# Recurrence of a selective-scan block: decays in two PSUM banks, GpSimd makes every scan input, output banks shared

## What was changed

The decays go to PSUM banks 3 and 6 in turn, so the decays of tile n wait for the scan of tile n-2. The relu half of softplus stays in its PSUM bank until the step size is made. GpSimd makes all twelve scan inputs, and delta*u of chunks 1 and 2 as well; ScalarE makes all four copies of B. B's spread has one bank, C's two, and the outputs of chunks 0 and 1 share one bank; the spreads are issued at other places. The declarations of signals and a helper for views are left out of the diff.

```diff
 assert all(SHIFTS - n <= 1 for n in FOLDED) and DIRECT == list(range(DIRECT[0], DIRECT[-1] + 1))
-DVE_IN = (1,)
-DVE_COPY = (1,)
 LAG = 10
...
         uc, uu, sz, delta, dab, du = (by_chunk() for _ in range(6))
-        DA, HS = 4, 6
-        dA = [part(SG * T).rearrange("p (x n) -> p x n", n=SEQ) for _ in range(DA)]
+        HS = 6
         hs = [part(SG * T) for _ in range(HS)]
...
         XS, DT = [B[1], B[2], B[3]], [B[6], B[0], B[7]]
-        BC = [B[5], B[1], B[6], B[0], B[7], B[5], B[1], B[6]]
-        YS = [B[2], B[3], B[4]]
+        BS, CS = B[5], [B[1], B[0]]
+        DA = [B[3], B[6]]
+        YS = [B[2][:, 0:T], B[2][:, T:2 * T], B[4][:, 0:T]]
...
+                bank_ = CS[g % 2] if part_ else BS
                 for j in range(SG):
                     s = part_ * STATE + g * SG + j
-                    ins = mm(BC[2 * g + part_][:, j * T:(j + 1) * T], pick[:, s:s + 1].broadcast_to([HALF, P]),
-                             bcT[:, :])
+                    ins = mm(bank_[:, j * T:(j + 1) * T], pick[:, s:s + 1].broadcast_to([HALF, P]), bcT[:, :])
                 ins.then_inc((b_mm, c_mm)[part_], 1)
...
                         pe.wait_ge(hc_ready, TILES + 1)
-                    ins = mm(YS[c][:, 0:T], ident, hs[n % HS][:, j * T:(j + 1) * T], g == 0 and j == 0,
-                             g == GROUPS - 1 and j == SG - 1)
+                    ins = mm(YS[c], ident, hs[n % HS][:, j * T:(j + 1) * T], g == 0 and j == 0 and c != 1,
+                             n in (TILES - 2, TILES - 1) and j == SG - 1)
                 ins.then_inc(y_sum, 1)
             spread(0, 0)
             spread(0, 1)
-            pe.wait_ge(relu_done, CH)
+            pe.wait_ge(delta_ready, CH)
+            spread(1, 1)
+            pe.wait_ge(b_copied[0], 1)
             spread(1, 0)
-            spread(1, 1)
-            spread(2, 0)
             pe.wait_ge(z_ready, 1)
-            keep_warm(8, B[3])
+            keep_warm(8, B[7])
+            mm(B[7][:, 0:DIM], ident, h3[:, :], True, False)
             for n in range(TILES):
                 sum_states(n)
-                if n == 0:
-                    pe.wait_ge(b_copied[0], 1)
-                    spread(2, 1)
-                if n == CH - 1:
-                    spread(3, 0)
-                    pe.wait_ge(b_copied[1], 1)
-                    spread(3, 1)
-                    pe.wait_ge(b_copied[2], 1)
-                    mm(B[7][:, 0:DIM], ident, h3[:, :], True, False)
+                g = n // CH
+                if n % CH == 1 and 0 < g + 1 < GROUPS - 1:
+                    pe.wait_ge(b_copied[g + 1], 1)
+                    spread(g + 2, 0)
+                if n % CH == CH - 1 and g + 2 < GROUPS:
+                    spread(g + 2, 1)
             for c in range(CH):
...
                 act.wait_ge(b_mm, g + 1)
-                act.activation(b_sb[g][:, :], BC[2 * g][:, :], ACT.Copy).then_inc(b_copied[g], 1)
+                act.activation(b_sb[g][:, :], BS[:, :], ACT.Copy).then_inc(b_copied[g], 1)
             def decays(n):
                 g, c = divmod(n, CH)
-                if n >= DA:
-                    act.wait_ge(scanned, n - DA + 1)
+                if n < len(DA):
+                    act.wait_ge(dA_zero, n + 1)
+                else:
+                    act.wait_ge(scanned, n - len(DA) + 1)
                 for j in range(SG):
                     s = SG * g + j
-                    ins = act.activation(dA[n % DA][:, j * CI:(j + 1) * CI, 1:],
+                    ins = act.activation(by_seq(DA[n % 2][:, :])[:, j * CI:(j + 1) * CI, 1:],
                                          delta[:, c, :].rearrange("p (b n) -> p b n", b=CI)[:, :, 1:], ACT.Exp,
...
                                    ).then_inc(z_ready, 1)
-                if n % CH == 1 and n // CH + 1 < GROUPS and n // CH + 1 not in DVE_COPY:
+                if n % CH == 1 and n // CH + 1 < GROUPS:
                     copy_b(n // CH + 1)
...
-            for n in range(DA):
-                ch.step(V.memset(dA[n][:, :, 0:1], 0.0))
             dve.wait_ge(h3_turned, 2)
...
                 dve.wait_ge(abs_done, c + 1)
-                V.tensor_scalar(delta[:, c, :], DT[c][:, 0:T], cols[:, c, TAPS + 1:TAPS + 2], 0.0, ALU.add, ALU.max
+                V.tensor_scalar(DT[c][:, 0:T], DT[c][:, 0:T], cols[:, c, TAPS + 1:TAPS + 2], 0.0, ALU.add, ALU.max
                                 ).then_inc(relu_done, 1)
             def step_size(c):
                 dve.wait_ge(relu_done, c + 1)
                 dve.wait_ge(sp_ready, c + 1)
-                V.tensor_tensor(delta[:, c, :], delta[:, c, :], dab[:, c, :], ALU.add).then_inc(delta_ready, 1)
-            def step_input(c):
-                dve.wait_ge(delta_ready, c + 1)
-                dve.wait_ge(u_ready, c + 1)
-                V.tensor_tensor(du[:, c, :], delta[:, c, :], uu[:, c, :], ALU.mult).then_inc(du_ready, 1)
+                V.tensor_tensor(delta[:, c, :], DT[c][:, 0:T], dab[:, c, :], ALU.add).then_inc(delta_ready, 1)
+            def clear_first(n):
+                V.memset(by_seq(DA[n][:, :])[:, :, 0:1], 0.0).then_inc(dA_zero, 1)
+            dve.wait_ge(u_ready, CH)
+            clear_first(0)
             relu(0)
             relu(1)
             step_size(0)
+            dve.wait_ge(delta_ready, 1)
+            V.tensor_tensor(du[:, 0, :], delta[:, 0, :], uu[:, 0, :], ALU.mult).then_inc(du_ready, 1)
+            clear_first(1)
             relu(2)
-            step_input(0)
             step_size(1)
             step_size(2)
-            step_input(1)
-            step_input(2)
-            dve.wait_ge(du_ready, CH)
-            def by_state(ap):
-                return ap.rearrange("p (j t) -> p j t", j=SG)
-            def state_in(n):
-                if n not in DVE_IN:
-                    return
-                g, c = divmod(n, CH)
-                dve.wait_ge(b_copied[g], 1)
-                if n >= HS:
-                    dve.wait_ge(y_sum, n - HS + 1)
-                V.tensor_tensor(by_state(hs[n % HS]), by_state(b_sb[g][:, :]),
-                                du[:, c, :].unsqueeze(1).broadcast_to([P, SG, T]), ALU.mult).then_inc(dbu_ready, 1)
             def scan(n):
-                if n in DVE_IN:
-                    dve.wait_ge(dbu_ready, DVE_IN.index(n) + 1)
-                else:
-                    dve.wait_ge(dbu_pool, POOL_IN.index(n) + 1)
+                dve.wait_ge(dbu_ready, n + 1)
                 dve.wait_ge(dA_ready, n + 1)
-                V.tensor_tensor_scan(hs[n % HS][:, :], dA[n % DA][:, :, :].rearrange("p x n -> p (x n)"),
-                                     hs[n % HS][:, :], 0.0, ALU.mult, ALU.add).then_inc(scanned, 1)
+                V.tensor_tensor_scan(hs[n % HS][:, :], DA[n % 2][:, :], hs[n % HS][:, :], 0.0, ALU.mult, ALU.add
+                                     ).then_inc(scanned, 1)
...
                     o = slice(a, a + size)
-                    V.tensor_tensor(hs[n % HS][:, o], hs[n % HS][:, o], BC[2 * g + 1][:, o], ALU.mult
+                    V.tensor_tensor(hs[n % HS][:, o], hs[n % HS][:, o], CS[g % 2][:, o], ALU.mult
                                     ).then_inc(hc_ready, 1)
-            def copy_b(g):
-                dve.wait_ge(b_mm, g + 1)
-                V.tensor_copy(b_sb[g][:, :], BC[2 * g][:, :]).then_inc(b_copied[g], 1)
             for n in range(TILES):
-                if n % CH == 0 and n // CH + 1 in DVE_COPY:
-                    copy_b(n // CH + 1)
-                if n == 0:
-                    state_in(n)
                 scan(n)
-                if n + 1 < TILES:
-                    state_in(n + 1)
                 if 0 < n <= LAG:
                     state_out(n - 1)
                 if n >= LAG:
                     state_out(n)
             dve.wait_ge(sz_ready, 1)
             for c in range(CH):
-                dve.wait_ge(y_sum, TILES - CH + c + 1)
-                V.tensor_tensor(yz[:, c, :], YS[c][:, 0:T], sz[:, c, :], ALU.mult).then_inc(yz_ready, 1)
+                dve.wait_ge(y_sum, TILES - CH + max(c, 1) + 1)
+                V.tensor_tensor(yz[:, c, :], YS[c], sz[:, c, :], ALU.mult).then_inc(yz_ready, 1)
             dve.wait_ge(out_mm, 1)
...
             root()
-            for i, n in enumerate(POOL_IN):
+            for n in range(TILES):
                 g, c = divmod(n, CH)
-                pool.wait_ge(du_ready, c + 1)
+                if n == 0:
+                    pool.wait_ge(du_ready, 1)
+                elif n < CH:
+                    pool.wait_ge(delta_ready, c + 1)
+                    pool.wait_ge(u_ready, c + 1)
+                    G.tensor_tensor(du[:, c, :], delta[:, c, :], uu[:, c, :], ALU.mult).then_inc(du_made, 1)
+                    pool.wait_ge(du_made, c)
                 pool.wait_ge(b_copied[g], 1)
                 if n >= HS:
                     pool.wait_ge(y_sum, n - HS + 1)
                 G.tensor_tensor(hs[n % HS][:, :].rearrange("p (j t) -> p j t", j=SG),
```

(10 more changed lines are left out.)

## The program it belongs to

```python
delta = softplus(xp[..., 32:] @ W_dt + b_dt)
A = -exp(A_log)
def step(h, t):
    dt, Bt, Ct, ut = t
    dA = exp(dt[:, :, None] * A)                                  # decay
    h = dA * h + dt[:, :, None] * Bt[:, None, :] * ut[:, :, None] # scan input
    y = einsum('bs,bds->bd', Ct, h)
    return h, y
y = scan(step) * silu(z)
return y @ W_out
```

## Where the time went without the edit

| what | us |
|---|---|
| time, median of 3 (lowest, highest) | 161.27 (160.99, 162.78) |
| all executions, the profiled one among them | 160.99, 161.27, 162.78 |
| span of the profiled execution on the slowest core | 159.3 |
| spans of the 8 cores | 156.4 to 159.3 |
| first scan starts, second | 109.87, 113.31 |
| two scans of the middle start | 126.33, 128.48 |
| last scan starts | 135.10 |
| last product with C ends | 137.10 |
| first sum of states starts, last ends | 116.12, 138.89 |
| VectorE's scan input of tile 1; its copy of B | 1.69; 0.69 |
| VectorE's two last products delta*u | 1.58 together |
| four decays on ScalarE; a copy of B there | 1.25; 0.6 |
| three output products with silu(z), last ends | 139.22 |

### Its profile

How to read it: one execution, slowest core, us unless ns; L and a number is a source line. 1 busy time by engine, 2 the same in 40 slices (tenths; PEclk the granted TensorE clock), 3 DMA queues, 4 the chain that set the end, 5 groups by cost and what they waited for, 6 DMA issues and landing times.

```text
span 159.3 us, 2434 instructions; the slowest of 8 cores (156.4 to 159.3 us)
## 1 busy us (share of the span) xinstructions
PE 132.9 (83%) x914; PEld 102.2 (64%) x920; DVE 81.7 (51%) x208; ACT 59.3 (37%) x175; POOL 37.4 (23%) x42
## 2 busy tenths in 40 slices
PE   8665896989999999999999998985089549979980
PEld 2421484755755677888888894962088449949960
DVE  0049966525572610110111025479999999636862
ACT  3043110642461444343134420789667670002210
POOL 1029214204102200000000001008959990010001
PEclk9999789999999999999999999999758985799998
DMA  4899999999999999971000000000000000000000
GB/s 134 214 306 326 250 242 217 333 393 308 345 353 343 290 223 203 182 197 67 0 0 0 0 4 0 0 0 0 0 4 0 0 2 0 0 0 4 2 0 25
DMA packets 5179, 19.78 MB, mean 124 GB/s; under 512 B 968, under 2 KB 1616, under 8 KB 4464
## 3 DMA queue, kind: packets, MB, share of 16 engines
q1 hardware_dynamic: 5168, 19.63, 43.8%
HBM read 19.53 MB, written 0.10 MB: 123 GB/s over the span
## 4 chain that ended last, share of the span: by engine, by line
PE 51%; DVE 18%; issue 14%; ACT 7%; DMA 5%; POOL 2%; SPq 1%; POOLq 0%; DVEq 0%; ACTq 0%
PE bank L330 50%; DVE w L1133 8%; DMA late<-in_tok_w 5%; ACT w L812 4%; DVE early L873 3%; POOL rstd L1244 2%; DVE st L894 1%; ACT early L725 1%; DVE w L1145 1%; DVE half_b L909 1%; DVE h L899 1%; DVE mv L896 0%; ACT w L798 0%; POOLq L99 0%; ACT w L792 0%
## 5 line engine op out<-in xcount | busy, mean ns | idle before, releaser
L330 PE MATMUL bank<-w,cst 128*128 128x128 f32 x96 | 17.7, 353 | 9.3 <-DVE w L1145 9.3
L330 PE MATMUL bank<-h2T,w 128*128 128x128 f32 (+1 forms) x192 | 25.4, 308 | 0.0
L1244 POOL TENSOR_TENSOR rstd<-ve,half_neg 128x1 f32<-128x1 f32 x7 | 3.9, 565 | 90.9 <-DVE ve L904 78.5
L1304 POOL TENSOR_TENSOR w<-b_sb,w 128x512 f32<-128x512 f32 x11 | 21.3, 1960 | 12.4 <-ACT b_sb L803 10.0
L330 PEld LDWEIGHTS bank<-w,cst 128*128 128x128 f32 x96 | 16.1, 258 | 11.2 <-DVE w L1145 11.2
L330 PEld LDWEIGHTS bank<-h2T,w 128*128 128x128 f32 (+1 forms) x192 | 20.0, 187 | 5.0
L759 ACT ACTIVATE he<-bank,cst 128x128 f32<-128x128 f32 x48 | 13.3, 376 | 22.0 <-PE bank L330 22.0
L330 PE MATMUL bank<-const-bfloat16-1.0 128*128 128x512 bf16 x66 | 19.0, 411 | 2.2 <-ACT zraw L825 1.1
L1133 DVE TENSOR_TENSOR_SCAN w<-w 128x512 f32<-128x512 f32 x12 | 19.2, 1598 | 0.0
L1042 DVE SCALAR_TENSOR_TENSOR acc<-bank,cw,acc 128x192 f32<-128x192 f32 x8 | 3.3, 418 | 28.5 <-PE bank L330 28.5
L330 PE MATMUL bank<-w,he 128*128 128x192 f32 x96 | 17.2, 332 | 0.0
(11 more groups left out here) (207 smaller groups left out, 165.8 us busy)
## 6 DMA issues: line engine op xcount, KB each, us to landing
w<-in_w SPq DMA_DIRECT2D x4, 1152.0 KB, 26.9
w<-in_w1a SPq DMA_DIRECT2D x4, 768.0 KB, 23.8
late<-in_tok_w SPq DMA_DIRECT2D x6, 480.0 KB, 9.8
late<-in_f SPq DMA_DIRECT2D x2, 864.0 KB, 27.6
w<-in_w1b SPq DMA_DIRECT2D x4, 384.0 KB, 24.1
qkv_w<-in_qkv SPq DMA_DIRECT2D x2, 432.0 KB, 15.0
f_w<-in_f SPq DMA_DIRECT2D x1, 864.0 KB, 29.1
xdt_wT<-in_xdt_wT SPq DMA_DIRECT2D x1, 576.0 KB, 14.3
```

Source lines behind the costliest of these rows:

```text
L330: return nc.tensor.matmul(o, l, r, start=first, stop=last)
L1244: G.tensor_tensor(rstd[:, n:n + 1], ve[:, n:n + 1], half_neg[:, n:n + 1], ALU.pow).then_inc(rstd_ready, 1)
L1304: G.tensor_tensor(hs[n % HS][:, :].rearrange("p (j t) -> p j t", j=SG), b_sb[g][:, :].rearrange("p (j t) -> p j t", j=SG), du[:, c, :].uns ...
```

## Forecast, written ahead of the run

VectorE was taken to bound the kernel around the change. 7 us from the earlier last scan, minus 1.5 for the clock, plus 0.5 for a shorter tail, gave 6 us off: 155.2 us, between 152.5 and 159.0.

## Timing with the edit

Run time went down by 4.6%.

The changed kernel takes 155.03 us (median; 153.45 to 157.36) beside 161.55 us for the kernel before (160.99 to 162.78): ratio 0.9535, 95% interval 0.9448 to 0.9621, so 4.65% faster, about 7.5 us by the ratio. Both kernels ran four times here; the ratio compares fast runs alone and leaves out the changed kernel's 157.36 us, while the medians, which differ by 6.5 us, take it in. The profiled execution took 153.45 us and its slowest core spans 151.7 us (before: 159.3); the eight cores span 149.9 to 151.7 us.

What follows compares the result with a forecast made beforehand.

Steps and rivals of the forecast that it cites:

- What bounds the stage: Recurrence: VectorE sets the pace; contention with GpSimd slows scans with both operands in SBUF from 1.21 to 1.65 us.
- The step per tile: VectorE, from scan to scan: falls from 2.15 to about 1.71 us for some nine tiles, 4 us in all.
- The moved work: VectorE loses one scan input (1.69 us) and one copy of B (0.69 us); two step inputs (1.58 us) go to GpSimd.
- keep ahead of VectorE: Recurrence: GpSimd, at 1.3 us per tile, stays ahead of VectorE's step of 1.71 us.
- The last scan: VectorE, end of the recurrence: starts near 128 us, not at 135.10, so 7 us earlier.
- The step that missed: the clock: TensorE's sums: part of them expected at the lower clock level, costing 1 to 2 us at the end.
- shorter tail: End of the kernel: a further 0.5 us expected off the time.
- The rival of the sums at 1.2 GHz all through: TensorE: twelve sums of 2.07 us, last near 138.5 us as before, time 161 us; no chance of its own given.

## Review

### Why the prediction was right

The main cause, stated outright: VectorE's scan and GpSimd's product held each other up as long as both operands of the scan lay in SBUF. The kernel went from 161.55 to 155.03 us. With the changed kernel's decays put back in SBUF and nothing else, it took 162.01 us beside 162.04 us for the kernel before. The scans went from 1.21 to 1.63 us in the mean and GpSimd's inputs from 1.28 to 1.98 us. With the decays in SBUF but GpSimd's inputs cut from 512 to 32 columns, the scans took 1.22 us from the third on and the time was 153.68 us (one execution). The second, smaller cause is the work taken off VectorE: with it given back and the decays left in PSUM the kernel took 157.44 us.

**What bounds the stage.** The prediction held that VectorE sets the pace and that its scan is slowed from 1.21 to 1.65 us by GpSimd, read from two things in the trace before: the scans after GpSimd's last input took 1.21 us, and the product with C, one operand of which lies in PSUM, took 0.66 us with or without GpSimd beside it. Both readings held.

How they hold each other up shows where the trace gives the start of both. In the kernel before with more warming matmuls, GpSimd's product comes first: it runs from 121.27 to 122.55 us, its usual 1.28 us. VectorE's scan starts at 121.97 and ends at 123.63, that is 1.08 us after GpSimd was done. The scan lost 0.45 us of the 0.58 us of overlap, which fits standing still for most of it. In the kernel before, one scan comes first:

```profile
118.15 1.21 DVE L1133 TENSOR_TENSOR_SCAN w<-w 128x512 f32<-128x512 f32 x1
...
118.36 2.06 POOL L1304 TENSOR_TENSOR w<-b_sb,w 128x512 f32<-128x512 f32 x1 [1.80 <-PE bank L330]
```

Here the scan takes its 1.21 us though GpSimd works beside it, and GpSimd's product loses 0.78 us of 1.00 us of overlap. So the slow scan is not slow whenever GpSimd works, as the prediction had it, but when GpSimd's product began before it. In the steady stretch each begins while the other is at work and both lose: the scan 0.44 us, GpSimd's product 0.91 us (2.187 for 1.28).

That fits the Trainium skill, SBUF — State Buffer, section "Who interferes with whom": a VectorE instruction with two SBUF inputs contends with a GpSimd instruction that reads SBUF, the order of issue decides which of them is blocked, and with at most one SBUF input, outside the two-port modes, there is no contention. The runs here agree: 1.63 us in the mean with two SBUF inputs, 1.21 us with one.

**The step per tile.** Forecast 1.71 us in place of 2.15; measured 1.71. From the second scan to the last it was 17.78 us instead of 21.79, 4.0 us less, as forecast, but not in nine equal parts: of the ten steps in between seven became 0.44 us shorter each (3.1 us), the first became 0.9 us shorter, as the second scan had taken 2.17 us, and two stayed as they were. The prediction counted two steps too many and left that long scan out; that the two make up for each other is luck.

**The moved work.** The prediction named one scan input (1.69 us), one copy (0.69 us) and two small products (1.58 us). With the 4 us of the steps these add to 8 us; it took 7, so 3 us for the moved work, and gave no reason for the difference. Measured from GpSimd's first input to the second scan: 3.08 us in place of 5.80, so 2.7 us less. Only 1.7 us of that is the moved work: with it given back and the decays left in PSUM this stretch was 4.79 us, so 1.0 us is the contention's. The prediction also had GpSimd keep ahead of VectorE; the first two scans waited 1.5 us in all for its inputs. The two parts don't simply add: moved to GpSimd while the decays were in SBUF, the same work shortened the way from GpSimd's first input to the last scan by 0.5 us only, as GpSimd's inputs, at up to 2.2 us each, then kept VectorE waiting (2.6 us in all).

**The last scan.** Forecast near 128 us, measured 128.34; from GpSimd's first input to the start of the last scan it was 20.8 to 20.9 us on every core, in place of 27.6 to 27.7.

**The step that missed: the clock.** The prediction took 1.5 us off for sums at 1.2 GHz and added 0.5 us for a shorter tail. In the profiled execution the sums ran at 2.4 GHz: the granted clock was 1.00 from 113 to 131 us on all eight cores, and on the slowest core the first sum too ran at full speed. It now follows the warming matmuls without a gap, where TensorE had stood 5.3 us before and the first sum then took 2.07 us; in the kernel before, with all but 0.45 us of that gap filled by more warming matmuls, it took 1.16 us. In the execution that took 157.36 us one core's mean clock was 0.936 and its span 155.6 us, the others' at most 151.8 us; no trace of it was kept, so whether its sums ran at 1.2 GHz stays open. And the shorter tail was 0.9 us, on one core of eight; on the other seven the part after the last scan is 23.3 us before and after, within 0.1 us. The sum without the deduction is 6.8 us in the middle and up to 0.9 us at the end, which is 7.6 us in the spans (159.3 to 151.7) and 7.5 us by the ratio, against the 6 us forecast. The medians differ by 6.5 us, so that the forecast of 155.2 us lies so near 155.03 us is in part luck.

**The rival of the sums at 1.2 GHz all through (161 us)** did not come. That the clock did not set the pace in the kernel before is shown by 22 more warming matmuls there: the early sums took 1.16 us in place of 2.07, the time was 163.03 us, ratio 1.0057 (0.9999 to 1.0115).

### What to carry to other kernels

Where GpSimd and VectorE work side by side, look for VectorE instructions with both operands in SBUF that get faster once GpSimd is idle, and for a GpSimd operation whose shortest time is well under its median; if another engine makes one of those operands, let it write that operand to PSUM. Do this before moving work to GpSimd: with the contention in place the moved work shortened the recurrence by 0.5 us, without it by 1.7 to 2.7 us. And price a clock that falls on an engine off the pace only where the pace depends on it: nearly doubling the speed of the early sums in the kernel before changed nothing.

### What the runs showed of the hardware

- Which of the two is held up follows from which began first: a scan that began 0.21 us ahead of GpSimd's product took 1.21 us and the product 2.06; a scan that began 0.70 us after it took 1.66 us and the product 1.28.
- The scan of 128x512 costs the same with its decays in PSUM (1.21 us) as in SBUF without GpSimd beside it (1.22 us), and four decays of 128x120 cost ScalarE 1.21 us into PSUM and 1.25 us into SBUF.
- Waiting for the other engine is recorded as busy time of the instruction: GpSimd's product reads 2.19 us and VectorE's scan up to 2.29 us with its decays in SBUF, and none of the excess is listed as idle. The shortest of GpSimd's group (1.275 us) shows it, and a scan of 1.21 us beside others of 1.65.
- A lower clock of TensorE reached VectorE by way of ScalarE in one kernel, the one with the work given back to VectorE: sums at 1.2 GHz delayed a spread of B, its copy, the next decays, and so one scan by 0.93 us. On the two cores at 2.4 GHz the scan had no wait.
